# Indirect transfers without a limit for their indices, in a four-layer graph network on one core

## The chip, the cores and the metric

The kernel runs on one core of a Trainium2 chip. The metric is the device time of one execution in microseconds (us), as a median over runs. A core has five engines that run side by side, each with its own instruction stream: TensorE (PE, with its weight loads shown apart as PEld), VectorE (DVE), ScalarE (ACT), GpSimd (POOL) and SyncE (SP). Work that one engine hands to another is ordered by semaphores. An indirect transfer is a DMA whose row addresses come from a list of indices in on-chip memory; here POOL alone issues such transfers.

## The reference

The input is a graph: 3125 nodes with 256 features each, and 50000 edges (source node, target node, two attributes), sorted by target. Each of four layers normalises the features, applies a graph layer and adds the result to the features:

```
h = relu(layernorm(x));  x = x + gcn(h)        # two graph convolutions, 256 -> 128 -> 256
h = relu(layernorm(x));  x = x + edge_att(h)   # messages per edge, softmax over all edges, 4 heads
h = relu(layernorm(x));  x = x + gat3(h)       # three attention layers, 4 heads of 64
h = relu(layernorm(x));  x = x + gat(h)        # one attention layer with self loops
```

The convolution sums, for each node, the features of its sources scaled by the degrees. The second layer mixes two projections of each edge's source by the edge's attributes, scores the message, and sums messages by target, weighted with exp(score). The attention layers do a softmax over each node's incoming edges. All of it is in float32.

## The kernel before

The nodes are padded to 25 blocks of 128. The program is a sequence of blocks (a block is a stretch in which every engine has its own instruction list; at its end all engines meet, each with a DRAIN instruction first):

- `adjacency` turns the edge list into a dense matrix of edge counts in DRAM (`table`, 16-bit floats). 128 x 392 edges are worked off in 28 groups of 14 columns. DVE compares each column's keys with all keys of the group (`same`), PE counts equal keys, DVE chooses a cell for each edge (`cells`, lines 665 to 669), ACT writes the count as a value (line 608), and POOL adds 128 values into the table for each column with an accumulating indirect transfer (`group`, line 462). `landed` makes POOL wait until all 14 transfers of a group have arrived. A ring of four groups (`SLOTS`) lies between DVE and POOL.
- In the same block the edges are sorted by target block. DVE computes each edge's place; 105 of the 392 columns are sorted by matmuls on PE, whose operands ACT weighs (line 589, 45 activations in each later group), and the other 287 columns are scattered into `records` in DRAM by POOL, one indirect transfer for a column (`scatter_records`, line 140). 40 of these follow the last 20 groups two by two. The other 247 are dealt over the blocks that follow: 12 beside the first normalisation, 16 beside the first projection, 8 beside `split_scaled`, 88 beside each of the two convolution passes, then 4, 12, 16 and 3.
- `edge_layer` works on the sorted edges: 26 groups of 16 tiles of 128 edges. For each tile POOL gathers 128 rows of 136 floats from `node_rows` (line 1053) into a ring of three groups (`ROWS_RING`). ACT scales one half of each row (`reverse_of`, line 1110) and makes one-hot matrices, DVE forms scores and messages and the weighted values (line 1218), PE sums them by target, DVE adds the sums to the accumulators.
- The four attention layers (lines 1332 to 1720) read the table with plain transfers and have no indirect ones.

POOL's order is the order in which these lists are written: in `adjacency` a group's two waits (its cells, its values), 14 transfers, in the later 20 groups two scatters, and then the wait for landing; in `edge_layer` a wait for a free ring place and 16 gathers. The three kinds of transfer are 392, 287 and 416 of POOL's 1116 counted instructions.

Each transfer of the kernel before names a limit, the largest index that is allowed. The limit is read from a register of the issuing engine, which a MOVE instruction loads ahead of each transfer. The MOVE shows in the profile as an instruction of POOL's sequencer, POOLq, at the transfer's line; it is not among the counted instructions.

Of the kernel before, what the change touches and what calls it, by code (L numbers as in the profile page):

```python
# [12 lines left out]
U32 = mybir.dt.uint32  # L13
RMAX = bass.bass_isa.ReduceOp.max

P = 128
# [3 lines left out]
NP = NB * P  # L20
# [7 lines left out]
TAB = (NP + PAD_ROWS) * NP  # L28
# [80 lines left out]
TILES = LG * NLG  # L109
# [27 lines left out]
def scatter_records(pool, records, n):  # L137

    for t in range(records.next, min(records.next + n, SCATTERED)):
        pool.indirect_dma_start(out=records.dram, out_offset=bass.IndirectOffsetOnAxis(records.place[:, t:t + 1], 0),  # L140
                                in_=records.rec[:, t, :], in_offset=None, bounds_check=P * TILES - 1).then_inc(records.scattered, 16)
    records.next = min(records.next + n, SCATTERED)


# [4 lines left out]
def normalise(nc, tag, x, h, records=None):  # L149

    with ExitStack() as ctx:
# [14 lines left out]
        @block.gpsimd  # L166
        def _(pool):
            if records is not None:
                scatter_records(pool, records, 12)
# [36 lines left out]
def project(nc, tag, h, kk, weights, width, out, ident, stacked=None, loaded=None, shared=None,  # L206
# [9 lines left out]
    with ExitStack() as ctx:  # L216
# [26 lines left out]
        @block.gpsimd  # L243
        def _(pool):
            if biased:
                pool.wait_ge(bias_in, 16)
                for g in range(NG):
                    rows = biased[0][:, g * BG:(g + 1) * BG, :]
                    pool.tensor_tensor(rows, rows, bias_all[:].to_broadcast([P, BG, 256]), ALU.add).then_inc(bias_added, 1)
                pool.wait_ge(bias_added, NG)  # L250
            if records is not None:
                scatter_records(pool, records, 4 if biased else 16)
# [67 lines left out]
def adjacency(nc, src, dst, attr, table, table_zero, zeros, room, room2, key_rows, ident, dinv, records, nodes, nodes_loaded):  # L320
# [7 lines left out]
    with ExitStack() as ctx:  # L328
# [17 lines left out]
        value = s.sb("value", [P, SLOTS, GT], F16)  # L346
# [71 lines left out]
        @block.sync  # L418
        def _(sync):
            sync.dma_start(src_i[:], src).then_inc(edges_in, 16)  # L420
            sync.dma_start(dst_i[:], dst).then_inc(edges_in, 16)
            sync.dma_start(at[:], attr.rearrange("p (t c) -> p t c", c=2)).then_inc(attr_in, 16)
            sync.wait_ge(keys_copied, 1)
            sync.dma_start(key_rows.rearrange("(c t) p -> t c p", c=4), key_t[:]).then_inc(keys_out, 16)
            sync.wait_ge(keys_out, 16)
            sync.wait_ge(empty_set, 2)
            for k in range(4):
                sync.dma_start(records.dram.rearrange("(p j) c -> p (j c)", p=P)[:, k * TILES:(k + 1) * TILES], empty[:]).then_inc(empty_out, 16)
            with sync.Fori(0, CELL_TURNS) as i:
                for u in range(SLOTS):  # L430

                    sync.wait_ge(row_free, i * SLOTS + u + 1)
                    sync.sem_inc(sp_pass, 1)
                    sync.dma_start(rows[:, u, :], key_rows[bass.ds((i * SLOTS + u) * GT, GT), :]
                                   .rearrange("(a t) p -> a (t p)", a=1).to_broadcast([P, GT * P])).then_inc(row_in[u], 16)
            sync.wait_ge(ordered_ready, 1)
            sync.dma_start(records.by_matmul, ordered).then_inc(ordered_out, 16)
            sync.wait_ge(ordered_out, 16)

        @block.gpsimd  # L440
        def _(pool):
            pool.memset(ident[:], 0.0).then_inc(ident_set, 1)
            pool.wait_ge(ident_set, 1)
            pool.affine_select(out=ident[:], in_=ident[:], compare_op=ALU.not_equal, fill=1.0, base=0,
                               pattern=[[-1, P]], channel_multiplier=1).then_inc(ident_set, 1)
            pool.sem_inc(cells_free, SLOTS)
            pool.memset(after[:], 1.0).then_inc(consts_set, 1)
            pool.iota(slot_i[:], pattern=[[1, T]], base=NP * NP, channel_multiplier=T).then_inc(consts_set, 1)
            pool.iota(number_i[:], pattern=[[1, P]], base=0, channel_multiplier=0).then_inc(consts_set, 1)
            pool.iota(tile_i[:], pattern=[[1, TILES]], base=0, channel_multiplier=0).then_inc(consts_set, 1)  # L450
            pool.wait_ge(consts_set, 4)

            pool.affine_select(out=after[:], in_=after[:], compare_op=ALU.is_gt, fill=0.0, base=0,
                               pattern=[[1, P]], channel_multiplier=-1).then_inc(consts_set, 1)
            pool.wait_ge(table_zero, ZD * 16)
            def group(n, u):
                pool.wait_ge(cells_ready, n + 1)
                pool.sem_inc(pool_pass, 1)
                pool.wait_ge(values_ready, SLOTS + n + 1)
                pool.sem_inc(pool_pass, 1)  # L460
                for k in range(GT):
                    pool.indirect_dma_start(out=table.rearrange("(w o) -> w o", o=1),  # L462
                                            out_offset=bass.IndirectOffsetOnAxis(cell[:, u, k:k + 1], 0),
                                            in_=value[:, u, k:k + 1], in_offset=None, bounds_check=TAB - 1,
                                            compute_op=ALU.add).then_inc(added, 16)

            def landed(n):
                pool.wait_ge(added, (n + 1) * (16 * GT))
                pool.sem_inc(cells_free, 1)
            with pool.Fori(0, PLAIN_TURNS) as i:  # L470
                for u in range(SLOTS):
                    group(i * SLOTS + u, u)
                    landed(i * SLOTS + u)
            pool.wait_ge(ranked, 1)
            pool.wait_ge(empty_out, 64)
            for n in range(PLAIN_TURNS * SLOTS, G):
                group(n, n % SLOTS)
                scatter_records(pool, records, 2)
                landed(n)
# [509 lines left out]
def edge_layer(nc, records, node_rows, ident, x):  # L989
# [3 lines left out]
    with ExitStack() as ctx:  # L993
        s = Scope(nc, ctx, "l1")
        rec = s.sb("rec", [P, TILES, 4], F32)
# [16 lines left out]
        value = s.sb("value", [P, 2, LG, MW], F32)  # L1012
# [20 lines left out]
        gathered = [s.pool_dma_sem(f"gathered{u}") for u in range(ROWS_RING)]  # L1033
        block = ctx.enter_context(nc.Block())

        @block.sync
        def _(sync):
            sync.dma_start(value[:].rearrange("p v k f -> p (v k f)")[:, 0:4 * TILES], records.by_matmul).then_inc(rec_in, 16)
            sync.wait_ge(records.scattered, SCATTERED * 16)
            sync.dma_start(rec[:], records.dram.rearrange("(p j) c -> p j c", p=P)).then_inc(rec_in, 16)  # L1040

        @block.gpsimd
        def _(pool):
            pool.iota(number_i[:], pattern=[[1, P]], base=0, channel_multiplier=0).then_inc(number_set, 1)
            scatter_records(pool, records, T)
            pool.wait_ge(rec_ready, 1)
            for g in range(NLG):
                u = g % ROWS_RING
                if g >= ROWS_RING:
                    pool.wait_ge(row_free, g - ROWS_RING + 1)  # L1050
                for k in range(LG):
                    j = g * LG + k
                    pool.indirect_dma_start(out=row[:, u, k, :], out_offset=None, in_=node_rows,  # L1053
                                            in_offset=bass.IndirectOffsetOnAxis(rec[:, j, 0:1].bitcast(U32), 0),
                                            bounds_check=NP - 1).then_inc(gathered[u], 16)

        @block.tensor
        def _(pe):
# [72 lines left out]
        def _(dve):  # L1131
# [89 lines left out]
            def blocks_of(g):  # L1221
                _, at = nc.values_load_multi_w_load_instructions(records.tile_block[0:1, g * LG:(g + 1) * LG],
                                                                 engines=(mybir.EngineType.DVE,), min_val=0, max_val=NB - 1)
                return at
# [582 lines left out]
```

## Time and profile before

| | |
|---|---|
| median of 3 runs | 4178.35 us |
| the runs | 4176.12, 4178.35, 4188.84 us |
| profiled execution, span of its instructions | 4187.9 us |
| POOL busy | 1390.3 us, 33% of the span |
| DVE busy | 3293.7 us, 79% |
| blocks with indirect transfers | 83 to 1901 us of the span |

The profiled execution's own time is known by its span: the time from the first to the last instruction. A busy share over the whole span says little here, since POOL's work lies in the first half and the attention layers, which take the other half, use it hardly at all. So the profile is read stage by stage. "Idle before, released by issue" means that the engine waited for nothing that the profile shows. A name with a q (POOLq, SPq) is an engine's sequencer, which reads instructions, loads registers and handles waits.

### The profile page before, as it was taken

Reading aid. Unit: us, or ns where it says so; the run is one execution under the profiler, and the core shown is the slowest. Engines: PE = TensorE matmul, PEld = TensorE weight load, DVE = VectorE, ACT = ScalarE, POOL = GpSimd, SP = SyncE. Lnnn points to the kernel's source line nnn. Section 1 sums busy time; section 2 is a strip of 40 time slices with the busy share of each in tenths; the row PEclk is TensorE's granted clock in tenths of the full one; section 3 lists DMA queues with packets and bytes.
Section 4 is the critical chain, followed back from the end, with each engine's and each line's share of the span. In section 5 each row is a group of like instructions: output and inputs, shape, how many; then the busy total and the mean of one; then the engine's idle time right before and its main releaser. Section 6 shows DMA issues by size and latency. Waiting matters only on the chain. (4 is left out here: it accounts for less than half of the span.)

```text
span 4187.9 us, 78245 instructions
## 1 busy us (share of the span) xinstructions
PE 2915.8 (70%) x28223; PEld 2513.0 (60%) x28223; DVE 3293.7 (79%) x5805; ACT 2707.3 (65%) x5587; POOL 1390.3 (33%) x1116
## 2 busy tenths in 40 slices
PE   1224545436872566663699996999977999769997
PEld 1112323224442333342599995999977999769997
DVE  4996777744333677777699996999969999689998
ACT  1236666751013454452499994999948999679997
POOL 1777888877666777770000000000000000000000
PEclk9997667668996666766799997999988999789999
DMA  8222222216632112121112111121211122102122
GB/s 299 27 27 37 35 29 36 10 9 160 166 75 62 51 49 51 49 49 9 40 48 80 46 54 42 47 67 52 64 43 43 48 72 62 42 11 79 48 62 65
DMA packets 327220, 245.38 MB, mean 59 GB/s; under 512 B 83400, under 2 KB 315082, under 8 KB 325834
## 3 DMA queue, kind: packets, MB, share of 16 engines
q1 hardware_dynamic: 243348, 187.18, 15.1%
q0 software_dynamic: 78944, 29.73, 6.8%
q10 hardware_dynamic: 4566, 23.91, 1.4%
q8 instruction: 195, 3.19, 0.3%
q14 instruction: 167, 1.37, 0.1%
HBM read 212.41 MB, written 28.32 MB: 57 GB/s over the span
## 5 line engine op out<-in xcount | busy, mean ns | idle before, releaser
L462 POOL DMA_INDIRECT table<-adj_value,adj_cell x392 | 626.9, 1599 | 217.5 <-issue 217.5
L762 DVE TENSOR_SCALAR_CACHE_REDUCE adj_same<-adj_rows,adj_key 128x1792 bf16<-128x1792 f32 (+1 forms) x392 | 457.7, 1209 | 141.3 <-PE adj_ps_c L535 81.5
L1053 POOL DMA_INDIRECT l_row<-node_rows,l_rec x416 | 461.5, 1109 | 135.0 <-issue 126.2
L1067 PE MATMUL l_ps<-l_value,l_hot 128*128 128x260 f32 x832 | 346.6, 579 | 179.6 <-issue 93.8
L535 PE MATMUL adj_ps_c<-adj_pair,adj_same 128*128 128x2 bf16 x2940 | 130.4, 165 | 488.5 <-DVE adj_same L762 163.6
L1600 PE MATMUL g3a_ps<-g_parts,g3a_pos 128*128 128x195 bf16 x2500 | 429.4, 248 | 38.6 <-DVE g3a_side L1706 37.4
L1600 PE MATMUL g2a_ps<-g_parts,g2a_pos 128*128 128x195 bf16 x2500 | 429.0, 248 | 37.6 <-DVE g2a_side L1706 36.1
L1600 PE MATMUL g0a_ps<-g_parts,g0a_pos 128*128 128x195 bf16 x2500 | 429.1, 248 | 36.1 <-DVE g0a_side L1706 34.5
L1600 PE MATMUL g1a_ps<-g_parts,g1a_pos 128*128 128x195 bf16 x2500 | 427.9, 248 | 37.5 <-DVE g1a_side L1706 36.1
L535 PEld LDWEIGHTS adj_ps_c<-adj_pair,adj_same 128*128 128x128 bf16 x2940 | 125.3, 103 | 542.3 <-issue 516.4
L1602 PE MATMUL g3a_ps<-g_parts,g3a_side 128*128 128x195 bf16 x2500 | 429.1, 248 | 0.0
L1602 PE MATMUL g0a_ps<-g_parts,g0a_side 128*128 128x195 bf16 x2500 | 429.0, 248 | 0.0
L1602 PE MATMUL g2a_ps<-g_parts,g2a_side 128*128 128x195 bf16 x2500 | 428.8, 248 | 0.0
L1602 PE MATMUL g1a_ps<-g_parts,g1a_side 128*128 128x195 bf16 x2500 | 427.7, 248 | 0.0
L1621 ACT ACTIVATE g3a_side<-g_er,g_elb 128x512 f16<-128x512 f32 (+1 forms) x700 | 403.2, 665 | 14.8 <-PE g3a_ps L1602 13.7
L1621 ACT ACTIVATE g2a_side<-g_er,g_elb 128x512 f16<-128x512 f32 (+1 forms) x700 | 402.5, 669 | 13.0 <-PE g2a_ps L1602 12.2
L1621 ACT ACTIVATE g0a_side<-g_er,g_elb 128x512 f16<-128x512 f32 (+1 forms) x700 | 402.5, 669 | 13.1 <-PE g0a_ps L1602 12.2
L1621 ACT ACTIVATE g1a_side<-g_er,g_elb 128x512 f16<-128x512 f32 (+1 forms) x700 | 402.2, 667 | 12.1 <-PE g1a_ps L1602 11.3
L1067 PEld LDWEIGHTS l_ps<-l_value,l_hot 128*128 128x128 f32 x832 | 220.6, 284 | 276.0 <-issue 185.7
L140 POOL DMA_INDIRECT records<-rec,place x287 | 283.7, 989 | 128.5 <-issue 80.1
L1110 ACT ACTIVATE l_tmp<-l_row,l_rec 128x64 f32<-128x64 f32 x416 | 102.1, 333 | 339.1 <-DMA l_row<-node_rows,l_rec 339.1
L1600 PEld LDWEIGHTS g3a_ps<-g_parts,g3a_pos 128*128 128x128 f16 x2500 | 244.1, 98 | 49.8 <-issue 40.4
(417 smaller groups left out, 7173.9 us busy)
## 6 DMA issues: line engine op xcount, KB each, us to landing
gcn_cols<-table SPq DMA_DIRECT2D x24, 1600.0 KB, 9.9
g_cols<-table SPq DMA_DIRECT2D x32, 1024.0 KB, 5.3
adj_rows<-key_rows SPq DMA_DIRECT2D x28, 896.0 KB
table<-zeros ACTq DMA_DIRECT2D x8, 2512.5 KB, 26.9
g_cols<-table SPq DMA_DIRECT2D x16, 1152.0 KB, 5.7
g_cols<-table SPq DMA_DIRECT2D x24, 768.0 KB, 4.5
g_er<-er_rows SPq DMA_DIRECT2D x64, 256.0 KB, 3.4
g_cols<-table SPq DMA_DIRECT2D x12, 864.0 KB, 4.9
```

What stands on the lines that cost most here:

```text
L140: pool.indirect_dma_start(out=records.dram, out_offset=bass.IndirectOffsetOnAxis(records.place[:, t:t + 1], 0), in_=records.rec[:, t, :], ...
L462: pool.indirect_dma_start(out=table.rearrange("(w o) -> w o", o=1), out_offset=bass.IndirectOffsetOnAxis(cell[:, u, k:k + 1], 0), in_=valu ...
L535: last = pe.matmul(ps[u][:, 2 * k:2 * k + 2], same[:, r * GT + k, :], equal, start=(j == 0 and k == 0), stop=False, skip_group_check=True)
L762: dve.tensor_scalar(same[:, r * GT + j:(r + 1) * GT, :].rearrange("p k q -> p (k q)"), rows[:, u, j * P:GT * P], key[:, bass.ds(n * GT + j ...
L1053: pool.indirect_dma_start(out=row[:, u, k, :], out_offset=None, in_=node_rows, in_offset=bass.IndirectOffsetOnAxis(rec[:, j, 0:1].bitcast( ...
L1067: pe.matmul(ps[:, j % BANKS, 0:MW], hot[:, g % 2, k, :], value[:, g % 2, k, :], start=True, stop=True).then_inc(summed, 1)
L1110: last = act.activation(tmp[:, v, k, :], row[:, u, k, D:2 * D], ACT.Copy, scale=rec[:, j, 3:4])
L1600: pe.matmul(bank[:, 0:HW], pos[:, slot, b - b0, j * P:(j + 1) * P], parts[:, b, 0, k, :], start=(b == 0), stop=False, skip_group_check=True)
L1602: last = pe.matmul(bank[:, HW:2 * HW], side[:, slot, b - b0, j * P:(j + 1) * P], parts[:, b, 1, k, :], start=False, stop=(b == NB - 1), sk ...
L1621: last = act.activation(side[:, slot, b - b0, 0:width], er[:, n % 2, 0:width], ACT.Sigmoid, bias=t["elb"][:, b, k:k + 1], scale=STEEP)
```

## The change

The argument `bounds_check` is dropped at the three places where indirect transfers are issued. With it go the MOVE that loads the limit's register ahead of each transfer and, in the instruction, the mark that there is a limit to compare with; 392 + 287 + 416 executions are touched. No instruction is moved: the order of the transfers, waits and all other instructions on every engine is what it was.

```diff
     for t in range(records.next, min(records.next + n, SCATTERED)):
         pool.indirect_dma_start(out=records.dram, out_offset=bass.IndirectOffsetOnAxis(records.place[:, t:t + 1], 0),
-                                in_=records.rec[:, t, :], in_offset=None, bounds_check=P * TILES - 1).then_inc(records.scattered, 16)
+                                in_=records.rec[:, t, :], in_offset=None).then_inc(records.scattered, 16)
...
                     pool.indirect_dma_start(out=table.rearrange("(w o) -> w o", o=1),
                                             out_offset=bass.IndirectOffsetOnAxis(cell[:, u, k:k + 1], 0),
-                                            in_=value[:, u, k:k + 1], in_offset=None, bounds_check=TAB - 1,
+                                            in_=value[:, u, k:k + 1], in_offset=None,
                                             compute_op=ALU.add).then_inc(added, 16)
...
                     pool.indirect_dma_start(out=row[:, u, k, :], out_offset=None, in_=node_rows,
-                                            in_offset=bass.IndirectOffsetOnAxis(rec[:, j, 0:1].bitcast(U32), 0),
-                                            bounds_check=NP - 1).then_inc(gathered[u], 16)
+                                            in_offset=bass.IndirectOffsetOnAxis(rec[:, j, 0:1].bitcast(U32), 0)).then_inc(gathered[u], 16)
```

## Rows read from the trace of the kernel before

**Rows 1.** The page, parts 1 and 2: busy by engine, POOL's tenths in 40 slices.

```profile
PE 2915.8 (70%) x28223; PEld 2513.0 (60%) x28223; DVE 3293.7 (79%) x5805; ACT 2707.3 (65%) x5587; POOL 1390.3 (33%) x1116
...
POOL 1777888877666777770000000000000000000000
```

**Rows 2.** The page, part 5: groups; count, busy us, mean ns, idle before, releaser.

```profile
L462 POOL DMA_INDIRECT table<-adj_value,adj_cell x392 | 626.9, 1599 | 217.5 <-issue 217.5
...
L1053 POOL DMA_INDIRECT l_row<-node_rows,l_rec x416 | 461.5, 1109 | 135.0 <-issue 126.2
...
L140 POOL DMA_INDIRECT records<-rec,place x287 | 283.7, 989 | 128.5 <-issue 80.1
```

**Rows 3.** By line: ns min/median/max, first and last start in us.

```profile
L462 POOLq MOVE  x392: 29/29/37, 82.4 to 885.9; - x196
L462 POOL DMA_INDIRECT table<-adj_value,adj_cell x392: 1535/1545/3966, 83.4 to 904.1; - x196
...
L140 POOL DMA_INDIRECT records<-rec,place x287: 969/975/1617, 354.2 to 1293.2; - x144
...
L1053 POOLq MOVE  x416: 29/29/29, 1306.3 to 1876.6; - x139
L1053 POOL DMA_INDIRECT l_row<-node_rows,l_rec x416: 1009/1013/2420, 1307.2 to 1894.1; - x139
```

**Rows 4.** POOL's timeline at four places: start, us, line, [idle before].

```profile
303.24 1.54 POOL L462 DMA_INDIRECT table<-adj_value,adj_cell  x1 [0.31 <-issue]
...
324.39 1.91 POOL L462 DMA_INDIRECT table<-adj_value,adj_cell  x1 [2.62 <-issue]
...
975.70 0.97 POOL L140 DMA_INDIRECT records<-rec,place  x1 [0.30 <-issue]
...
1401.25 1.01 POOL L1053 DMA_INDIRECT l_row<-node_rows,l_rec  x1 [0.30 <-issue]
```

**Rows 5.** Waits, 354 to 906 us: total us, times, longest.

```profile
ACT adj_value L608 <- DVE adj_cell L669: 153.2, 18, 9.1
PE adj_ps_c L535 <- ACT zeros L589: 140.3, 9, 15.8
PE adj_ps_c L535 <- ACT h L589: 92.7, 6, 15.7
```

**Rows 6.** Timeline at groups 8 and 27 of the adjacency block.

```profile
322.19 0.17 DVE L669 TENSOR_TENSOR adj_cell<-adj_pick,adj_key 128x14 uint32<-128x14 f32 x1
...
873.28 0.17 ACT L608 CAST adj_value<-adj_ps_c 128x14 f16<-128x14 f32 x1 [8.06 <-DVE adj_cell L669]
...
879.92 1.56 POOL L462 DMA_INDIRECT table<-adj_value,adj_cell  x1 [0.30 <-issue]
```

**Rows 7.** Line 328, end of the adjacency block: ns, start us.

```profile
L328 SPq DRAIN  x1: 7/7/7, 903.3 to 903.3; - x1
L328 POOLq DRAIN  x1: 6462/6462/6462, 907.1 to 907.1; - x1
```

**Rows 8.** Line 216, end of the first projection, 940 to 960 us.

```profile
L216 POOLq DRAIN  x1: 14409/14409/14409, 940.3 to 940.3; - x1
...
L216 DVEq DRAIN  x1: 24/24/24, 951.1 to 951.1; - x1
```

**Rows 9.** Line 879, end of `split_scaled`.

```profile
L879 POOLq DRAIN  x1: 9783/9783/9783, 959.2 to 959.2; - x1
...
L879 DVEq DRAIN  x1: 10/10/10, 966.3 to 966.3; - x1
```

**Rows 10.** Line 811, end of the first convolution pass.

```profile
L811 POOLq DRAIN  x1: 22774/22774/22774, 1070.7 to 1070.7; - x1
...
L811 DVEq DRAIN  x1: 17/17/17, 1096.7 to 1096.7; - x1
```

**Rows 11.** Line 1218 in the edge layer: what ended DVE's idle time before it.

```profile
  ACT l_grow L1122: 46.5, 23
  ACT l_value L1119: 3.5, 1
```

**Rows 12.** Line 1110 in the edge layer: what ended ACT's idle time before it.

```profile
  DMA l_row<-node_rows,l_rec: 339.1, 26
```

## The prediction

> **What bounds the kernel now.** The page's busy shares come first: POOL is busy for 33% of the span, but its tenths show it at seven or more from the second slice to the nineteenth and at nothing after that [rows 1]. So the change can reach the first 1900 us only, and the question is where POOL ends last there.
>
> The groups by line come next. The three kinds of indirect transfer take 626.9 + 461.5 + 283.7 = 1372.1 of POOL's 1390.3 busy us [rows 1, 2]. POOL's timeline shows them back to back with 0.30 us between them, also where nothing is waited for [rows 4]: 1.545 + 0.30 = 1.85 us for an accumulate, 0.975 + 0.30 = 1.28 for a scatter, 1.013 + 0.30 = 1.31 for a gather, by the medians [rows 3]. I then compared, block by block, when POOL is done and when the others are:
>
> - Adjacency. In the last 20 groups POOL needs 14 x 1.85 + 2 x 1.28 = 28.5 us for a group, and with the slower transfers (the mean is 1.599, not 1.545 [rows 2]) some 29; it has no gap. Group 8's cells were ready at 322.4 and POOL began it at 324.4; group 27's values were ready at 873.45 and POOL began it at 879.9 [rows 4, 6]. So POOL is 6.5 us behind, not hundreds: a second loop runs at the same 29 us. Its links are PE, which waits 233 us for ACT's weights in 15 groups, and ACT, which waits 153.2 us in 18 groups for DVE's cells, which wait for PE's counts [rows 5]. At the block's end POOL's DRAIN lasts until 907.1 + 6.46 = 913.6, when the next of the others, SP, has been ready since 903.3 [rows 7].
> - Later scatters. POOL is done at 954.7 against DVE's 951.2 in the projection, and at 969.0 against 966.3 in the split [rows 8, 9]. In the first convolution pass it is done at 1093.5, before DVE at 1096.7 [rows 10].
> - Edge layer. Gathers start at 1307.2 and the last at 1894.1 [rows 3], 415 intervals of 1.41 us without a wait. ACT idles 339.1 us for them, 13 us in each of 26 groups [rows 12]. POOL is the pace.
>
> **The change part by part.** (a) The MOVEs. 1095 executions of 29 ns would be 32 us if they stood in POOL's line [rows 3]. They don't: the last MOVE of the gathers starts at 1876.6, while the last gather starts at 1894.1, so the sequencer is 17.5 us (13 transfers) ahead; in the adjacency it is 904.1 - 885.9 = 18.2 us ahead [rows 3]. The gap of 0.30 us is the same everywhere [rows 4], so it isn't the MOVE that makes it. Cost and gain: nothing. The cover is that queue of waiting transfers; where it runs dry, at the start of each of the 8 plain groups, at most 8 x 0.03 us would show, ahead of a group that isn't the last to end.
>
> (b) The comparison inside the transfer. POOL's instruction has to write 128 descriptors from 128 indices, and no row shows it without a limit. The lower end of the saving is zero or below; the upper end is the largest difference between two rows of this instruction with 128 indices, 1.545 - 0.975 = 0.570 us, what accumulation adds [rows 3]. The smallest difference is that of gather and scatter, 1.013 - 0.975 = 0.038 us, which is 0.3 ns for an index. A comparison that never fails is a small part of the work, nearer to the second, so I take d = 0.038 us and keep both ends.
>
> How long DMA_INDIRECT takes depends on its form, since the accumulate is 0.570 us longer than the scatter at the same 128 indices [rows 3]. The Trainium skill (DMA: Bandwidth & Descriptors, Anatomy of one DMA — SWDGE (gpsimd) path) calls descriptor generation small and says that many descriptors can be emitted before the added cost shows. By that rule the sum would be zero and the forecast 4178; the trace disagrees for accumulation, and no run here yet shows it for the limit.
>
> (c) What d is worth, by block, in this profiled execution:
>
> - Edge layer: all 416 gathers are on the path, 416 x 0.038 = 15.8 us. The next bound is near. DVE idles before its products only while ACT is late, for 46.5 + 3.5 = 50.0 us in 24 groups, about 2 us in each [rows 11]; ACT is late because it scales the next group's rows first, and waits for them. When those 50 us are gone, DVE's own order is the pace, so the layer cannot give more than 50, which is reached at d = 50 / 416 = 0.12.
> - Adjacency: 304 transfers lie between the starts of groups 8 and 27, and 304 x 0.038 = 11.6 us is more than there is room for: group 27 cannot start before its values, at 873.45, against 879.92 now, which leaves 6.5 us less the time that a start takes after its values. Group 8 took 324.39 - 322.36 = 2.0 us after its cells [rows 4, 6], so that time lies between 0 and 2.0; I allow 1.1 and count 5.4. Group 27's own 16 transfers add 0.6. Together 6.0, and never more than 913.6 - 903.3 = 10.3 [rows 7]. Late next: SP, which waits for the sorted records.
> - Projection and split: 16 and 8 scatters, 0.6 + 0.3 = 0.9, capped at 3.5 and 2.7 [rows 8, 9].
> - Convolutions: 176 scatters, hidden behind PE and DVE: nothing [rows 10]. If d were negative, the cover of 3.2 us is gone at -0.036.
> - The other 47 scatters (12 + 4 + 12 + 16 + 3) would be 1.8 us at the most, and I take nothing for them.
>
> Sum: 15.8 + 6.0 + 0.9 = 22.7 us of a span of 4187.9. The span lies 9.5 us above the median of the runs and inside their range, so I take the difference off the median: 4178.35 - 22.7 = 4155.7.
>
> **The rivals.**
> 1. No change: the comparison costs nothing, because something slower in the same instruction (the descriptors' writing) hides it. For: each form has a median close to its minimum, which looks like a fixed length, and 128 rows of 544 bytes take only 0.038 longer than 128 of 16 bytes [rows 3]. Against: accumulation costs 0.570. Time: 4178, or up to 12 us less when d is below 0.016 (5.4 + 456 x 0.016 = 12.7, with 416 + 16 + 16 + 8 = 456 transfers on the path).
> 2. The comparison is a large part: d from 0.12 on. For: 1.0 us for 128 indices is 7.9 ns for each, so even a fourth of that would be 0.25 us. Against: nothing shows such a share. The gain ends at the caps: 50.0 + 10.3 + 3.5 + 2.7 = 66.5, that is 4112. DVE bounds the edge layer then.
> 3. Slower: without a limit the instruction takes another path that is longer, at the same price of 0.038. For: the form decides the duration, in a way that a program's text doesn't show [rows 3]. Against: less work is asked for. It would hurt more than the same price helps, since POOL has no gap from 354 us to the end of the adjacency, and waits only for its own landings before: 432 + 416 transfers stand on the path, with 24 more of projection and split: 872 x 0.038 = 33.1 us, and 0.1 for the convolutions (88 x 0.038 = 3.3 against 3.2): 4211.6. It decides from d = -0.014 on, where 872 x 0.014 is 12.2 us.
> 4. The change doesn't do what it says, for instance because a limit is filled in from the table's size: 4178 as well, counted with rival 1.
>
> **How the numbers follow.** About 0.3%, 12.5 us, is what can be told from no change here. A saving of d between 0.016 and 0.12: 0.41, forecast 4155.7. Rival 2: 0.09. Rivals 1 and 4: 0.39. Rival 3: 0.11. So faster 0.50, same 0.39, slower 0.11. The range must hold the caps of rival 2, all of the forecast's case and all of rival 1, and leaves out most of rival 3: 4108 to 4192. Within the forecast's case alone it would be 4112 to 4166.
>
> **What would show it.** In the profile after, the median of each transfer on POOL is the first thing to read: 1.51, 0.94 and 0.975 by my value, unchanged by rival 1, 1.01 and up by rival 3. The gap of 0.30 us must stay with the MOVEs gone; if it shrinks, (a) was wrong and the gain is larger than (b) says. The adjacency's end must come some 6 us earlier, with group 27 of POOL starting about 1 us after its values; the edge layer's gathers must span some 16 us less, and DVE's idle time before its products must fall from 50 towards 34. If the transfers shorten and the edge layer doesn't, POOL wasn't its pace. If the second loop of the adjacency gets faster with POOL, it was tied to POOL, and that block gives up to 12 us instead of 6 (more than the cap if SP's data comes earlier too).

## The result and the profile after

Over four runs of each kernel on one chip the median went from 4181.52 to 4139.56 us: a ratio of 0.99 (95% interval 0.9888 to 0.9912), 42.0 us or 1.0% faster. The prediction was 4155.7, so the gain was nearly twice what was forecast. The time lies inside its range, and the sign is right. The terms are another matter. One of the four runs of the kernel with 4 products, further below, took 4404.3 us at a granted clock of 0.756, where its other three show 0.856 to 0.859, and is left out of the figures.

The page after, parts 1 and 5, with the lines that answer to [rows 1, 2] (groups: count, then busy us and mean ns, then idle time before and its releaser):

```profile
PE 2893.4 (70%) x28223; PEld 2498.7 (60%) x28223; DVE 3296.5 (80%) x5805; ACT 2707.9 (65%) x5587; POOL 1342.1 (32%) x1116
...
L462 POOL DMA_INDIRECT table<-adj_value,adj_cell x392 | 625.7, 1596 | 218.2 <-issue 145.5
...
L1053 POOL DMA_INDIRECT l_row<-node_rows,l_rec x416 | 419.6, 1009 | 134.4 <-issue 126.5
...
L140 POOL DMA_INDIRECT records<-rec,place x287 | 278.5, 971 | 130.0 <-issue 80.5
```

POOL lost 48.2 busy us, and 41.9 of them are the gathers' (461.5 to 419.6). The accumulates kept their time, the scatters gave 5.2 us. The views by line of after (ns minimum/median/maximum, first and last start) say the same of the undisturbed durations; against [rows 3] the medians moved by 1, 17 and 69 ns, and the MOVEs are gone:

```profile
L462 POOL DMA_INDIRECT table<-adj_value,adj_cell x392: 1534/1544/3965, 83.3 to 902.3; - x196
...
L140 POOL DMA_INDIRECT records<-rec,place x287: 952/958/1169, 353.8 to 1291.1; - x144
...
L1053 POOL DMA_INDIRECT l_row<-node_rows,l_rec x416: 940/944/2915, 1304.5 to 1849.6; - x139
```

Where the span got shorter is read from the ends of the blocks. Ends of the block ahead of the edge layer (line 974) and of the edge layer (line 993), first before, then after:

```profile
L974 POOLq DRAIN  x1: 6533/6533/6533, 1291.5 to 1291.5; - x1
...
L993 DVEq DRAIN  x1: 17/17/17, 1968.8 to 1968.8; - x1
```

```profile
L974 POOLq DRAIN  x1: 6747/6747/6747, 1289.2 to 1289.2; - x1
...
L993 DVEq DRAIN  x1: 17/17/17, 1925.4 to 1925.4; - x1
```

The edge layer lasts from the end of POOL's DRAIN to that of DVE's: 1298.0 to 1968.8 before, 1295.9 to 1925.4 after, so 670.8 and 629.5 us, which is 41.3 less. The blocks ahead of it gave 2.1 us. The remaining 5.1 us of the span's 48.5 lie in the attention layers, which have no indirect transfer; across the kernels that are run below, all with the same code there, that stretch varies between 2212 and 2219 us. So nearly all of the measured 42.0 is the edge layer.

In the adjacency block, POOL's DRAIN of [rows 7] now ends at 905.4 + 6.3 = 911.7 (913.6 before):

```profile
L328 POOLq DRAIN  x1: 6318/6318/6318, 905.4 to 905.4; - x1
```

The first four kernels below end that block at 909.1 to 911.8 us, with or without a limit in it: 1.9 us is within the spread, and nothing there can be put down to the limit.

### The profile page after: what moved, and what is told of

Read it like the earlier page. It is cut to its first block and busy times, and to the rows that moved or that the text cites. A ratio compares the mean times of both kernels' runs of the same rounds, so it can differ in the third digit from the quotient of the medians.

```text
span 4139.4 us, 77150 instructions
## 1 busy us (share of the span) xinstructions
PE 2893.4 (70%) x28223; PEld 2498.7 (60%) x28223; DVE 3296.5 (80%) x5805; ACT 2707.9 (65%) x5587; POOL 1342.1 (32%) x1116
## 5 line engine op out<-in xcount | busy, mean ns | idle before, releaser
L1053 POOL DMA_INDIRECT l_row<-node_rows,l_rec x416 | 419.6, 1009 | 134.4 <-issue 126.5
L1066 PE MATMUL l_ps<-l_value,l_hot 128*128 128x260 f32 x832 | 329.0, 554 | 162.4 <-DVE l_acc L1234 91.7
L1620 ACT ACTIVATE g2a_side<-g_er,g_elb 128x512 f16<-128x512 f32 (+1 forms) x700 | 402.7, 674 | 13.4 <-PE g2a_ps L1601 12.4
L1066 PEld LDWEIGHTS l_ps<-l_value,l_hot 128*128 128x128 f32 x832 | 209.7, 271 | 249.8 <-issue 170.0
L1109 ACT ACTIVATE l_tmp<-l_row,l_rec 128x64 f32<-128x64 f32 x416 | 102.1, 334 | 292.5 <-DMA l_row<-node_rows,l_rec 292.5
L1599 PEld LDWEIGHTS g3a_ps<-g_parts,g3a_pos 128*128 128x128 f16 x2500 | 244.0, 98 | 51.3 <-issue 41.9
```

The lines of the kernel that those rows point to most:

```text
L1066: pe.matmul(ps[:, j % BANKS, 0:MW], hot[:, g % 2, k, :], value[:, g % 2, k, :], start=True, stop=True).then_inc(summed, 1)
L1109: last = act.activation(tmp[:, v, k, :], row[:, u, k, D:2 * D], ACT.Copy, scale=rec[:, j, 3:4])
L1599: pe.matmul(bank[:, 0:HW], pos[:, slot, b - b0, j * P:(j + 1) * P], parts[:, b, 0, k, :], start=(b == 0), stop=False, skip_group_check=True)
L1620: last = act.activation(side[:, slot, b - b0, 0:width], er[:, n % 2, 0:width], ACT.Sigmoid, bias=t["elb"][:, b, k:k + 1], scale=STEEP)
```

## The experiments

Theory A after the result: comparing an index with a limit costs time inside the instruction, most in a gather; the MOVE costs nothing. Rival B: what was saved is the MOVE, or something else that the three edits do together. From the first four runs on, the question became which property of the gather makes the price (A1: that the index picks the source; A2: the length of the row), and why the mean fell by more than the median.

**One edit at a time.** The limit dropped at the gathers alone; at the scatters alone; at the accumulates alone. Each edit is one of the three of the change, and the other two keep their `bounds_check`.

> Only the 416 gathers of the edge layer lose their limit; scatters and accumulates keep it. Theory A (the limit is paid inside the gather, 0.069 us by median and 0.100 us by mean of 1109 and 1009 ns): the edge layer is 41 us shorter, all blocks ahead of it unchanged, the kernel near 4181.5 - 41 = 4140, ratio 0.990. Theory B (the gain needs all three places, for instance because the shorter list of instructions helps): less than half of it, above 4160.

> Only the 287 scatters lose their limit. Theory A: the median scatter falls from 975 to 958 ns as in the changed kernel; adjacency, projection and split end some 2 us earlier together, the gathers stay at 1013 ns by median, the kernel within 5 us of the kernel before. Theory B: gathers also get faster, and the kernel by 10 us or more.

> Only the 392 accumulates lose their limit. Theory A: their median stays at 1544 to 1545 ns and the adjacency ends where it did, at 913 us; the kernel unchanged within 5 us. If the accumulate's cost is set by the second loop's overlap and not by its own work, a change of 10 ns or more in the median would show here.

Measured: gathers alone 4140.84 us against 4186.83, ratio 0.9896 (0.9879 to 0.9912), and an edge layer of 627.0 us. Scatters alone: a single run of 4184.82, edge layer 671.3. Accumulates alone: a single run of 4182.14, edge layer 670.5. The rows by line of the three, each of its own kernel in that order:

```profile
L1053 POOL DMA_INDIRECT l_row<-node_rows,l_rec x416: 940/945/2932, 1303.0 to 1845.8; - x139
```

```profile
L140 POOL DMA_INDIRECT records<-rec,place x287: 953/959/1531, 353.5 to 1287.9; - x144
```

```profile
L462 POOL DMA_INDIRECT table<-adj_value,adj_cell x392: 1534/1544/3717, 83.4 to 902.3; - x196
```

What follows: the gathers' edit alone has the whole gain. Scatters get their 16 ns and the time doesn't move (the 2 us that were expected ahead of the edge layer are less than the spread there); accumulates get nothing.

**The limit kept, its MOVE taken away.** Three registers are loaded once, ahead of all transfers, and every transfer names its register:

```diff
+        self.limit = [nc.alloc_register(mybir.EngineType.Pool, f"limit{k}") for k in range(3)]
...
+            for reg, most in zip(records.limit, (P * TILES - 1, TAB - 1, NP - 1)):
+                pool.reg_mov(reg, most)
...
-                                            bounds_check=NP - 1).then_inc(gathered[u], 16)
+                                            bounds_check=records.limit[2]).then_inc(gathered[u], 16)
```

> All three limits are kept, but each stands in a register that is loaded once, so that 1095 MOVEs are gone and the comparison stays. Theory A (comparison): gathers at 1013, scatters at 975, accumulates at 1545 ns as before, the gap stays at 305 ns, the kernel within 0.3% of 4181. Theory C (the MOVEs were the cost): the whole gain is here too, near 4140.

Measured: 4183.48 us, ratio 0.9997 (0.9987 to 1.0006). The transfers keep the medians of before to 3 ns, the scatters with 972 ns:

```profile
L465 POOL DMA_INDIRECT table<-adj_value,adj_cell x392: 1534/1543/3963, 83.4 to 899.6; - x196
...
L1056 POOL DMA_INDIRECT l_row<-node_rows,l_rec x416: 1006/1010/3004, 1300.1 to 1888.4; - x139
```

What follows: 1095 MOVEs are worth nothing here, as the prediction had it, and rival B falls. The price is that of a limit named in the instruction. Theory A calls it the comparison, which no view shows by itself; the next run says how it grows with the indices.

**The forms by themselves.** The changed kernel with two stretches added behind its last block, in which POOL issues 12 limited and 12 unlimited transfers of each form in turn; DVE is idle in the first stretch ("quiet") and multiplies 128x512 floats without a pause in the second ("busy"). The total time contains this added work and is not compared.

```diff
+            for t in range(PT):
+                pool.indirect_dma_start(..., place[0:128, t + t:t + t + 1], 0), bounds_check=P * 2 * PT - 1).then_inc(arrived, 16)
+                u = 2 * t + 1
+                pool.indirect_dma_start(..., place[0:128, u:u + 1], 0)).then_inc(arrived, 16)
```

> The changed kernel with two probe blocks behind its end, so its total time is not compared. In each block POOL issues 11 forms of indirect transfer, 12 with a limit and 12 without in turn: gathers of 544, 128 and 16 bytes a row and of 544 bytes with 64 indices; scatters of 544 and 16 bytes, of 544 bytes with 64 indices, and of one 2-byte cell; accumulates of a 2-byte cell, of 16 bytes, and of a cell with 64 indices. In the first block DVE is idle, in the second it multiplies 128x512 floats without a break. Theory A1 (the side that the index picks decides: a gather pays 69 ns for its limit, a scatter 17, an accumulate 0, whatever the row's size): gathers of all sizes save 60 to 75 ns, scatters of all sizes 12 to 20, accumulates under 3. Theory A2 (the row's size decides): the 16-byte gather saves no more than the 16-byte scatter, about 17, and the 544-byte scatter about 69. Per index or fixed: with 64 indices the gather saves about 35 if the limit is paid for each index, about 69 if it is paid once. Contention: if the limit makes a gather more open to DVE's traffic, the mean difference in the second block is over 85 ns; if not, it equals that of the first block.

Measured with DVE idle, by line; of each pair the first has the limit. Gathers of 544 bytes, of 16 bytes, of 544 bytes with 64 indices; scatters of 544 bytes (accumulates of one 2-byte cell had a median of 1554 ns with and without):

```profile
L1866 POOL DMA_INDIRECT quiet_wide_gather_here<-quiet_wide_gather_rows,quiet_place x12: 1021/1025/1274, 4185.9 to 4214.5; - x12
...
L1867 POOL DMA_INDIRECT quiet_wide_gather_here<-quiet_wide_gather_rows,quiet_place x12: 940/947/972, 4187.4 to 4215.8; - x12
...
L1876 POOL DMA_INDIRECT quiet_thin_gather_here<-quiet_thin_gather_rows,quiet_place x12: 1021/1025/1025, 4252.0 to 4280.4; - x12
...
L1877 POOL DMA_INDIRECT quiet_thin_gather_here<-quiet_thin_gather_rows,quiet_place x12: 940/944/947, 4253.4 to 4281.7; - x12
...
L1881 POOL DMA_INDIRECT quiet_half_gather_here<-quiet_half_gather_rows,quiet_place x12: 960/964/981, 4284.8 to 4312.0; - x12
...
L1882 POOL DMA_INDIRECT quiet_half_gather_here<-quiet_half_gather_rows,quiet_place x12: 899/903/920, 4286.1 to 4313.3; - x12
...
L1886 POOL DMA_INDIRECT quiet_wide_scatter_rows<-quiet_wide_scatter_here,quiet_place x12: 984/988/1035, 4316.5 to 4344.8; - x12
...
L1887 POOL DMA_INDIRECT quiet_wide_scatter_rows<-quiet_wide_scatter_here,quiet_place x12: 969/969/992, 4317.9 to 4346.1; - x12
```

A row of 16 bytes pays as much as one of 544, so A2 falls; the side that the index picks decides, A1: 78 to 81 ns for a gather, 19 for a scatter, 0 for an accumulate. With 64 indices the gather's saving is still 61 ns, so of 81 some 41 are fixed and 0.3 ns are paid for each index. The scatter's 19 ns are the same with 64 indices (916 with and 897 without a limit). So only about half of the gather's price, and none of the scatter's, grows with the number of indices: a comparison of each index is not the whole of it. With DVE busy, the wide gather was 1226 with and 1064 without a limit: a difference of 162 ns, twice that of the quiet stretch. That asked for the next run.

**The forms apart.** The same, but the 12 limited transfers of a form come first and then the 12 unlimited ones.

> The two probe blocks again, but in each form the 12 transfers with a limit come first and then the 12 without, instead of in turn; the total time is not compared. Theory A3: with an idle DVE the limited gather falls from 1025 to the 1013 ns of the kernel before, the other stays at 944; beside the busy DVE the difference of the two (162 ns by median in turn) stays over 100. Rival (the larger difference beside a busy DVE came from the alternation): it falls to about 70 there.

Measured, quiet gathers: 1010 and 944, within 3 ns of the medians in the kernels. Beside the busy DVE neither expectation held (over 100, about 70): the difference is gone. By line, limited then unlimited; then POOL and DVE in the timeline (start, us, line, [idle before]):

```profile
L1865 POOL DMA_INDIRECT busy_wide_gather_here<-busy_wide_gather_rows,busy_place x12: 1086/1145/1557, 4659.2 to 4675.4; - x12
...
L1868 POOL DMA_INDIRECT busy_wide_gather_here<-busy_wide_gather_rows,busy_place x12: 1104/1143/1152, 4676.9 to 4692.8; - x12
...
4675.72 6.49 DVE L1838 TENSOR_TENSOR busy_product<-busy_left,busy_right 128x512 f32<-128x512 f32 x9
...
4678.29 1.14 POOL L1868 DMA_INDIRECT busy_wide_gather_here<-busy_wide_gather_rows,busy_place  x1 [0.31 <-issue]
4679.74 1.12 POOL L1868 DMA_INDIRECT busy_wide_gather_here<-busy_wide_gather_rows,busy_place  x1 [0.30 <-issue]
```

Nine products take 6.49 us, 0.72 each, and the gathers start 1.45 us apart: two products. The limited ones do the same, with 1.145 and the gap of 0.305. In the run before, a limited and an unlimited one together took 1.226 + 1.064 + 2 x 0.305 = 2.90 us, four products. So beside such products a transfer isn't longer by a share; it ends on DVE's beat, and a few ns more or less can cost a whole product or nothing.

**The beat in the kernels themselves.** The same shows in the timelines of the two kernels. DVE's eight weighted products in the edge layer of before, and POOL beside them:

```profile
1446.35 4.90 DVE L1218 TENSOR_TENSOR l_value<-l_msg,l_value 128x512 f32<-128x512 f32 x8 [1.74 <-ACT l_grow L1122]
...
1447.47 1.06 POOL L1053 DMA_INDIRECT l_row<-node_rows,l_rec  x1 [0.30 <-issue]
1448.83 1.50 POOL L1053 DMA_INDIRECT l_row<-node_rows,l_rec  x1 [0.30 <-issue]
1450.64 1.50 POOL L1053 DMA_INDIRECT l_row<-node_rows,l_rec  x1 [0.30 <-issue]
```

and of after:

```profile
1500.86 4.99 DVE L1217 TENSOR_TENSOR l_value<-l_msg,l_value 128x512 f32<-128x512 f32 x8
...
1500.56 0.94 POOL L1053 DMA_INDIRECT l_row<-node_rows,l_rec  x1 [0.30 <-issue]
1501.81 1.17 POOL L1053 DMA_INDIRECT l_row<-node_rows,l_rec  x1 [0.30 <-issue]
1503.28 0.94 POOL L1053 DMA_INDIRECT l_row<-node_rows,l_rec  x1 [0.30 <-issue]
```

Before, a product comes about every 0.60 us. A gather with its gap is 1.013 + 0.305 = 1.318 us, more than two of them, and once in step its starts are 1.81 apart, three. After, 1.249 is two of the slightly longer products (4.99 / 8 = 0.624), and most gathers pass at full speed. Two products without a gather beside them would take only 1.20 us, so here DVE waits a little as well: while gathers pass at full speed, products start 0.60 and 0.65 us apart in turn. Counted over the layer's whole timeline, what gathers take above their own median is, beside the weighted products, 25.3 us before (95 gathers) and 6.2 after (119); beside the messages, 13.4 and 17.3; elsewhere 1.4 and 3.4. Gathers of over 1.45 us fell from 50 to 4. Together that is 13.2 us: 19.1 won beside the weighted products, 5.9 lost again in the rest. With the median's 416 x 0.069 = 28.7 us it makes 41.9.

**Half of the gathers limited, in two arrangements.** In the changed kernel the limit is put back on every other gather (the diff), or on the first 13 of the 26 groups (the condition is then `g < NLG // 2`):

```diff
+                    at = bass.IndirectOffsetOnAxis(rec[:, j, 0:1].bitcast(U32), 0)
+                    if (g + k) % 2:
+                        pool.indirect_dma_start(out=row[:, u, k, :], out_offset=None, in_=node_rows, in_offset=at, bounds_check=NP - 1).then_inc(gathered[u], 16)
+                    else:
+                        pool.indirect_dma_start(out=row[:, u, k, :], out_offset=None, in_=node_rows, in_offset=at).then_inc(gathered[u], 16)
```

> The changed kernel, but with a limit again on every other gather of the edge layer, in alternate places from group to group. Theory A (each gather pays for its own limit, and POOL's gathers are the layer's pace): 208 gathers near 1013 ns and 208 near 944 by median in the same run, the edge layer 20 us longer than the changed kernel's 627 to 629, the time near 4161. Rival (the layer's pace is DVE's once any gathers are faster): the layer stays within 8 us of 629, or goes back to 670.

> The changed kernel, with a limit again on the gathers of the first 13 groups of the edge layer and none on those of the last 13: as many limits as with every other gather, but only one change from one kind to the other. Theory A3 (alternation itself costs, and each kind keeps its own price when it stands among its like): medians 1013 and 944 ns, means near 1109 and 1009, the edge layer near 650 us, the kernel near 4162, 12 us under the one with every other gather. Rival (a few limits are enough to hold the layer at its old pace, by the overlap with DVE): both means stay at 1050 or more and the layer at 660 or more, 4172 and up.

Measured: every other gather, 4175.32 us, ratio 0.9975 (0.9965 to 0.9985), edge layer 663.4; half of the groups, 4162.25, ratio 0.9947 (0.9931 to 0.9964), edge layer 649.9. By line, limited and unlimited, first of the alternating kernel and then of the other:

```profile
L1055 POOL DMA_INDIRECT l_row<-node_rows,l_rec x208: 1006/1025/1551, 1305.7 to 1881.4; - x104
...
L1057 POOL DMA_INDIRECT l_row<-node_rows,l_rec x208: 940/965/2915, 1302.5 to 1882.7; - x104
```

```profile
L1055 POOL DMA_INDIRECT l_row<-node_rows,l_rec x208: 1006/1010/2427, 1305.3 to 1597.3; - x104
...
L1057 POOL DMA_INDIRECT l_row<-node_rows,l_rec x208: 940/944/1452, 1598.6 to 1870.4; - x104
```

In halves each kind has its own price and the layer gains 20.9 us, half, as expected. In turn, both medians are higher by 15 to 21 ns, and the layer gains 7.4 us of 41.3: the expectation of 4161 missed. The gathers of the alternating kernel are busy 15.1 us longer than those of the other; half of it, 208 x 0.015 + 208 x 0.021 = 7.5 us, is the medians, and the rest is what they take above them beside DVE's products and messages. Part of the higher medians is in the quiet probe too, where a limited gather takes 1025 in turn and 1010 among its like. Why changing over costs, and why an unlimited gather behind a limited one is slower in the kernel, is open.

**Another beat.** In the changed kernel the weighted products are issued as 16 of 256 elements, or 4 of 1024, instead of 8 of 512; the sum is the same. The diff is that for 16; for 4, `1` becomes `4` in these lines, and PE's waits count accordingly.

```diff
-                items = [P, 2, H, D]
-                for k in (slice(k, k + 2) for k in range(0, LG, 2)):
+                items = [P, 1, H, D]
+                for k in (slice(k, k + 1) for k in range(0, LG, 1)):
```

> The changed kernel, with DVE's products of the edge layer in 16 instructions of 256 elements for a group instead of 8 of 512. The beat theory (beside DVE's back-to-back products a transfer of POOL starts in step with DVE's instructions, so its 1.25 us are rounded up to whole instructions of 0.60 us): with instructions near 0.34 us the rounding is finer, the mean gather falls from 1009 to under 990 ns with the median at 944, and the edge layer from 629 to about 615 to 622 us, unless DVE's own 8 more instruction starts a group (8 x 0.04 us) take it back; the kernel at 4128 to 4140. Rival (the loss is DVE's total traffic, not its beat): the mean gather stays within 10 ns of 1009 and the time within 0.2% of 4139.6 or above.

> The changed kernel, with the products in 4 instructions of 1024 elements for a group. Beat theory: with instructions near 1.17 us a transfer of 1.25 us is rounded up to two of them, 2.3 us; the longest gathers grow from about 1.5 to 2.0 us, and the mean gather changes by 15 ns or more against 1009. Rival (total traffic): longest and mean as in the changed kernel, within 10 ns. PE starts each group 0.6 us later in either.

Measured: 16 products, 4168.94 us, ratio to before 0.9961 (0.9947 to 0.9974); 4 products, 4163.22, ratio 0.9952 (0.9934 to 0.997). Both are slower than the changed kernel with its 0.99. The 4 products and the gathers beside them (by line, the page's group, and one place of the timeline):

```profile
L1217 DVE TENSOR_TENSOR l_value<-l_msg,l_value x104: 1215/1218/1227, 1335.9 to 1904.7; 128x1024 f32<-128x1024 f32 x104
...
L1053 POOL DMA_INDIRECT l_row<-node_rows,l_rec x416 | 443.5, 1066 | 134.4 <-issue 126.5
...
1480.26 4.63 DVE L1217 TENSOR_TENSOR l_value<-l_msg,l_value 128x1024 f32<-128x1024 f32 x4 [0.94 <-ACT l_grow L1121]
...
1482.61 1.97 POOL L1053 DMA_INDIRECT l_row<-node_rows,l_rec  x1 [0.30 <-issue]
```

A product of about 1.2 us, one every 1.14, is the new beat: 1.249 doesn't fit in one, and the gathers in step with it start 1.97 + 0.30 = 2.27 us apart, two products, as expected. Their mean rises from 1009 to 1066 ns with the median unchanged at 944, and what they take above the median beside these products is 35.0 us against 6.2. That is the beat theory's answer, in the kernel.

With 16 products the gathers keep to the beat as well (the page's group, and one place of the timeline):

```profile
L1053 POOL DMA_INDIRECT l_row<-node_rows,l_rec x416 | 414.4, 996 | 142.2 <-issue 125.4
...
1577.40 1.03 POOL L1053 DMA_INDIRECT l_row<-node_rows,l_rec  x1 [0.30 <-issue]
```

Sixteen products last 5.47 us, one starts every 0.336, and 1.03 + 0.30 is four of them: 1.249 is rounded up to 1.34. So the finer beat wins nothing beside the weighted products, where gathers take 6.9 us above their median (6.2 in the changed kernel). The mean falls to 996, where under 990 was expected, and mostly beside the messages (11.4 against 17.3). That part of the expectation failed, and so did the total of 4128 to 4140. The gathers' starts span 547.8 us (545.1 in the changed kernel), and yet the layer lasts 28.5 us longer, 657.9: DVE, busy 12.7 us longer in the layer (493.0 against 480.3), now sets the pace. Its idle time before line 1165, ended by nothing that the profile shows, rose as well, from 19.3 to 41.5 us; why isn't shown. ACT's waits of that kernel in the edge layer (us in total, times, longest):

```profile
ACT l_value L1118 <- DVE l_low L1207: 219.5, 23, 14.6
ACT l_tmp L1109 <- DMA l_row<-node_rows,l_rec: 96.4, 10, 41.9
```

ACT waits for gathered rows 96.4 us here, 292.5 in the changed kernel and 339.1 before [rows 12]; it waits for DVE instead. None of the kernels beat the changed one.

## Why the prediction was right and wrong, step by step

- **The MOVEs cost nothing.** Right, by the one run that takes them away alone (ratio 0.9997), and the gap of [rows 4] stayed at 0.30 us.
- **One price d = 0.038 us for all forms.** This step failed. It was the difference of two other rows and had nothing to do with the comparison. Measured, at the median: 0.069 for a gather, 0.017 for a scatter, 0.001 for an accumulate. Their sizes lie within the bounds named (zero or below, 0.570), but one number for three forms was wrong, although [rows 3] already showed that the form decides the duration. The 0.3 ns for an index that it stood for came out by chance, for the gather; the 41 ns that a gather pays besides, however many its indices are, were missing.
- **Edge layer, 15.8 us.** POOL was its pace, as read; this term was mis-sized, and it is the step that made the forecast too small. 416 x 0.038 became 416 x 0.100 = 41.6, and the block's ends give 41.3. Of this, 28.7 is the larger price and 13.2 is the beat, which the working didn't have at all. A sign of it stood in [rows 2, 3]: a mean of 1.109 beside a median of 1.013 is 40 us of long gathers, and the question what makes them long wasn't asked.
- **The cap of 50 us, reached at d = 0.12.** Not reached, but it was probably counted too low as well. DVE's waits in the edge layer (us in total, times, longest), before and then after:

```profile
DVE l_value L1218 <- ACT l_grow L1122: 51.1, 24, 10.4
DVE l_tms L1166 <- DMA l_row<-node_rows,l_rec: 26.4, 2, 21.2
DVE l_tms L1166 <- issue: 24.9, 24, 1.3
DVE l_acc L1235 <- PE l_ps L1067: 16.1, 37, 0.5
```

```profile
DVE l_tms L1165 <- DMA l_row<-node_rows,l_rec: 23.4, 2, 20.3
DVE l_tms L1165 <- issue: 19.3, 24, 1.3
DVE l_value L1217 <- ACT l_grow L1121: 18.1, 7, 9.7
DVE l_acc L1234 <- PE l_ps L1066: 12.6, 29, 0.5
```

  The wait before the products fell by 33.0 in this view, and the three other waits gave 12.1 together. Idle time that the working took as fixed was not. What is left before the products is 18.1 + 3.5 = 21.6 us of 51.1 + 3.5 = 54.6; [rows 11] end before the last groups and have 50.0, for which the forecast was 34. DVE now waits for ACT ahead of its products in 7 groups, where it did in 24. So DVE is the next bound, as the run with 16 products shows too.
- **Adjacency, 6.0 us.** Nothing beyond the spread. It failed with the price: an accumulate's limit is free, and the 40 scatters among them are worth 40 x 0.017 = 0.7 us. Whether group 27 is tied to its values, as the cap of this block supposed, remains untested, since POOL didn't get faster there.
- **Projection and split, 0.9 us; convolutions nothing.** At 24 x 0.017 = 0.4 us too small to see. Scatters alone left the time where it was.
- **The total.** 22.7 us were 15.8 and 6.9. The first was 25.5 too small, the second some 6 too large, and so the sum missed by less (19.3) than its main term did: that the errors partly cancel is luck. That the time lies inside the range is owed to the wide bounds kept for d, 0.016 to 0.12, which hold the 0.100 measured at the gather's mean.
- **The rivals.** Rival 1 holds for the accumulate, whose limit is free, and fails for the gather, whose limit is 69 of 1013 ns, on a path that is nothing but such instructions. The Trainium skill (DMA: Bandwidth & Descriptors, Anatomy of one DMA — SWDGE (gpsimd) path) calls descriptor generation small and says that many descriptors can be emitted before the added cost shows. The trace agrees on the second, as 64 more indices add only 41 ns to a gather (903 to 944), and differs on the first, as a transfer holds POOL for 0.94 us and more. Rival 2 needed 0.12 at the mean, and 0.100 came close. Rival 3 and rival 4 fell with the medians.

## What to carry to other kernels

When one engine issues the same transfer hundreds of times back to back, nanoseconds of the instruction count: multiply by the number on the path, and take the price for each form apart, since gather, scatter and accumulate paid 69, 17 and 1 ns for the same argument. If the mean of such an instruction lies well above its median, find the work beside which it gets longer before forecasting a saving; a small saving can step over a threshold there and be worth half as much again. A register load ahead of a queued transfer was free, and can stay.

## What the runs showed of the hardware beyond what was expected

- A limit's price depends on the side that the index picks and not on the row's length: gathers of 16 and of 544 bytes both paid about 80 ns when limited and unlimited ones took turns, and 66 to 68 when they came apart. A scatter paid the same 19 ns for 64 indices as for 128. Half as many indices shortened an unlimited gather only from 944 to 903 ns: the larger part of it isn't paid by the index.
- While DVE multiplies two operands from on-chip memory without a pause, transfers of one kind that POOL issues fall into step with it: from start to start they take a whole number of DVE's instructions (1.45 us for 2 x 0.72, 1.81 for 3 x 0.60, 1.34 for 4 x 0.336, 2.27 for 2 x 1.14). In the changed kernel, where a gather is only slightly longer than two products, DVE's products get a little longer instead (4.90 to 4.99 us for eight). The Trainium skill (GPSIMD Engine Reference, Specifications) says that GpSimd shares its on-chip memory interfaces with VectorE and contends with instructions that have two inputs there. The trace agrees, with 1.010 and 0.944 us rising to 1.145 and 1.143 beside such products; and beside additions that take one operand from PE's accumulators, gathers kept 0.94 to 0.95 us:

```profile
1496.59 1.56 DVE L1234 TENSOR_TENSOR l_acc<-l_acc,l_ps 128x260 f32 x3
...
1496.82 0.95 POOL L1053 DMA_INDIRECT l_row<-node_rows,l_rec  x1 [0.30 <-issue]
```

- Limited and unlimited gathers in turn are dearer than each kind among its like: 663.4 us for the edge layer against 649.9 with the same number of each.
- Open: what the instruction does with a limit, and why a gather pays four times what a scatter does, and an accumulate nothing.
